# A two-layer graph and feed-forward kernel: the first feed-forward encoder and experts from fp32r parts

### What does this kernel compute?

```python
x = x + L0_gnn(layernorm(x))         # x @ W.T + bias, W scattered from 21250 edges
x = x + L0_ffn(layernorm(x))         # below
x = x + L1_gnn(layernorm(x))         # GCN over 21250 edges, 1024 x 1024 weights
x = x + L1_ffn(layernorm(x))         # gated FFN, weights in 4 bits

def L0_ffn(x):
    flat = sigmoid(x @ enc_W + enc_b)                      # 1250 x 256
    cont = flat @ s2c_W + s2c_b                            # 1250 x 64
    logits = tanh(cont @ rW1 + rb1) @ rW2 + rb2            # 1250 x 8
    w, topi = top_k(softmax(logits), 2)                    # w / w.sum()
    h = relu(einsum('nm,emh->enh', cont, We1) + be1)       # 8 experts, 64 -> 128
    expert_out = einsum('enh,ehm->enm', h, We2) + be2      # 128 -> 64
    moe = gated sum of the two chosen experts              # 1250 x 64
    spikes = sigmoid(moe @ c2s_W + c2s_b)                  # 1250 x 256
    return layernorm(sigmoid(spikes @ dec_W + dec_b)) * ln_g + ln_b
```

### What was edited?

The encoder's weights and its turned input, and `cont`, are kept as high and low fp32r parts. The encoder sums three products (`PARTS`) for each 128 rows of the contraction. For router and experts `cont` is computed twice, on lanes 0 to 63 and 64 to 127, and the weights stand on 128 lanes as high part above and remainder below, so that one product with the high part of `cont` covers two of the terms, and a second one on 64 lanes adds the low part of `cont`. The weights are loaded (some twice) and split in the prologue. Transposes of `xn2` go to four banks (`Y[0]`, `Y[1]`, `TR[0]`, `TR[1]`). Buffers share memory: `xT2_high` with `hT`, `xT2_low` with `xn1`, `routT`, `contT_low` and `moeT` with `flatT`, `experts_high` with `dec`.

```diff
...
@@ -159,13 +160,23 @@
             B = [psum(nc, banks, f"B{i}", [128, 3 * 512]) for i in range(2)]
             TP = [psum(nc, banks, f"TP{i}", [128, 512]) for i in range(2)]
 
+        dec_at = aligned_base(nc)
         dec = sb(nc, ctx, "dec", [P, 2, D])
-        hT = sb(nc, ctx, "hT", [128, EX, PAIR])
+        hT_at = aligned_base(nc)
+        hT = sb(nc, ctx, "hT", [128, 2 * D])[:, 0:EX * PAIR].rearrange("p (e n) -> p e n", e=EX)
         xn2 = sb(nc, ctx, "xn2", [P, 2, D])
-        xT2 = sb(nc, ctx, "xT2", [128, KD, PAIR])
-        flatT = sb(nc, ctx, "flatT", [128, 2, PAIR])
-        contT = sb(nc, ctx, "contT", [M1, PAIR])
-        routT = sb(nc, ctx, "routT", [M1, PAIR])
+
+
+        xT2 = [nc.alloc_sbuf_tensor_at(n, [128, KD, PAIR], F32R, offset=at)
+               for n, at in (("xT2_high", hT_at), ("xT2_low", xn1_at))]
+        flat_at = aligned_base(nc)
+        flatT = sb(nc, ctx, "flatT", [128, 512])[:, 0:2 * PAIR].rearrange("p (c n) -> p c n", c=2)
+
+
+        routT = nc.alloc_sbuf_tensor_at("routT", [M1, PAIR], F32, offset=flat_at)
+        contT_low = nc.alloc_sbuf_tensor_at("contT_low", [M1, PAIR], F32R, offset=flat_at + 1024)
+        moeT = nc.alloc_sbuf_tensor_at("moeT", [M1, PAIR], F32, offset=flat_at + 1024)
+        contT_high = sb(nc, ctx, "contT_high", [128, PAIR], F32R)
         logits = sb(nc, ctx, "logits", [P, 2, EX])
         top8 = sb(nc, ctx, "top8", [P, 2, EX])
         top_i = sb(nc, ctx, "top_i", [P, 2, EX], U32)
@@ -187,29 +198,35 @@
 
         with ExitStack() as freed:
             assert aligned_base(nc) >= block_at
-            encW = sb(nc, freed, "encW", [128, KD, H1])
-            s2cW = sb(nc, freed, "s2cW", [128, 2, M1])
-            rW1s = sb(nc, freed, "rW1s", [M1, M1])
+            enc_at = aligned_base(nc)
+            encW = [sb(nc, freed, n, [128, KD, H1], F32R) for n in ("encW_low", "encW_high")][::-1]
+            enc_raw = nc.alloc_sbuf_tensor_at("enc_raw", [128, KD, H1], F32, offset=enc_at)
+            s2cW = sb(nc, freed, "s2cW", [128, 2, 2 * M1])
             rW2s = sb(nc, freed, "rW2s", [M1, EX])
-            We1s = sb(nc, freed, "We1s", [M1, EX, 128])
+            experts_at = aligned_base(nc)
+
+
+            experts = sb(nc, freed, "experts", [128, EX * 128 + M1], F32R)
+            experts_raw = nc.alloc_sbuf_tensor_at("experts_raw", [128, EX * 128 + M1], F32, offset=experts_at)
+            experts_high = nc.alloc_sbuf_tensor_at("experts_high", [128, EX * 128 + M1], F32R, offset=dec_at)
             We2s = sb(nc, freed, "We2s", [128, EX, M1])
             c2sW = sb(nc, freed, "c2sW", [M1, H1])
             encb = sb(nc, freed, "encb", [128, 2])
-            s2cb = sb(nc, freed, "s2cb", [M1, 1])
+            s2cb = sb(nc, freed, "s2cb", [128, 1])
             rb1s = sb(nc, freed, "rb1s", [M1, 1])
             be1s = sb(nc, freed, "be1s", [128, EX])
             c2sb = sb(nc, freed, "c2sb", [128, 2])
             rb2r = sb(nc, freed, "rb2r", [P, EX])
             be2r = sb(nc, freed, "be2r", [P, EX * M1])
         CT = nc.alloc_sbuf_tensor_at("CT", [P, CHUNKS, TILES, 128], I16, offset=room_at + CT_AT)
-        early = [nc.alloc_sbuf_tensor_at(f"early{n}", [P, AHEAD_TILES, 128], F32R, offset=room_at + EARLY_AT + 4096 * n)
-                 for n in range(4)]
+        early = [nc.alloc_sbuf_tensor_at(f"early{n}", [P, AHEAD_TILES, 128], F32R, offset=at)
+                 for n, at in enumerate((room_at + EARLY_AT, hT_at, room_at + EARLY_AT + 4096, hT_at + 4096))]
         early_high, early_low = early[0:2], early[2:4]
         early_values = [xn2[:, n, :].rearrange("p (i d) -> p i d", d=128) for n in range(2)]
         ahead_high, ahead_low = ahead
         ahead_value = nc.alloc_sbuf_tensor_at("ahead_value", [P, TILES, 128], F32, offset=room_at + W1H_AT + 2 * STAGE)
-        assert EARLY_AT + 4 * 4096 <= turned_at + 2 * 4 * KD * PAIR - room_at
-        mixed, moe, moeT, spikT = dec[:, :, 0:EX * M1], dec[:, :, EX * M1:EX * M1 + M1], contT, flatT
+        assert EARLY_AT + 2 * 4096 <= turned_at + 2 * 4 * KD * PAIR - room_at
+        mixed, moe, spikT = dec[:, :, 0:EX * M1], dec[:, :, EX * M1:EX * M1 + M1], flatT
         Y = [psum(nc, ctx, f"Y{i}", [128, 512]) for i in range(2)]
         DP = [psum(nc, ctx, f"DP{i}", [128, 512]) for i in range(2)]
         F = [psum(nc, ctx, f"F{i}", [128, 512]) for i in range(2)]
...
@@ -281,6 +299,9 @@
 
         def is_first(p):
             return isinstance(p, int) and p == 0
+
+        def xn2_bank(j):
+            return (*Y, *TR)[j]
 
         block = ctx.enter_context(nc.Block())
 
@@ -310,15 +331,16 @@
             def row(v, n):
                 return v.rearrange("(a n) -> a n", a=1).broadcast_to([P, n])
 
-            load(encW[:, :, :], enc_W.rearrange("(k p) m -> p k m", p=128))
+            load(enc_raw[:, :, :], enc_W.rearrange("(k p) m -> p k m", p=128))
+            for at in (0, M1):
+                load(experts_raw[at:at + M1, 0:EX * 128].rearrange("m (e h) -> m e h", e=EX), We1.rearrange("e m h -> m e h"))
+                load(experts_raw[at:at + M1, EX * 128:EX * 128 + M1], rW1)
+                load(s2cW[:, :, at:at + M1], s2c_W.rearrange("(k p) m -> p k m", p=128))
+                load(s2cb[at:at + M1, :], s2c_b.rearrange("(p a) -> p a", a=1), True)
             load(encb[:, :], enc_b.rearrange("(c p) -> p c", p=128), True)
-            load(s2cW[:, :, :], s2c_W.rearrange("(k p) m -> p k m", p=128))
-            load(s2cb[:, :], s2c_b.rearrange("(p a) -> p a", a=1), True)
-            load(rW1s[:, :], rW1)
             load(rb1s[:, :], rb1.rearrange("(p a) -> p a", a=1), True)
             load(rW2s[:, :], rW2)
             load(rb2r[:, :], row(rb2, EX))
-            load(We1s[:, :, :], We1.rearrange("e m h -> m e h"))
             load(be1s[:, :], be1.rearrange("e h -> h e"), True)
             load(We2s[:, :, :], We2.rearrange("e h m -> h e m"))
             load(be2r[:, :], row(be2.rearrange("e m -> (e m)"), EX * M1))
@@ -595,6 +617,8 @@
                 xn = (xn1, xn2)[k - 1]
                 if meanwhile is not None:
                     meanwhile()
+                if k == 1 and not isinstance(p, int):
+                    wait_at(dve, f_ready, 12 * p - 11)
                 if not is_first(p):
                     wait_at(dve, tr_ready[k - 1], 4 * p)
                 wait_at(dve, rstd_ready[k - 1], p + 1)
@@ -628,11 +652,20 @@
 
             def evacuate_xn2(p):
 
-                wait_at(dve, f_ready, 12 * p + 1)
                 for j in range(4):
-                    wait_at(dve, tr_ready[1], 4 * p + j + 1)
-                    dve.tensor_copy(xT2[:, 2 * j:2 * j + 2, :].rearrange("p a n -> p (a n)"),
-                                    Y[j % 2][:, 0:2 * PAIR]).then_inc(tr_free[1], 1)
+                    high, low = (t[:, 2 * j:2 * j + 2, :].rearrange("p a n -> p (a n)") for t in xT2)
+                    wait_at(dve, xn2_high, 4 * p + j + 1)
+                    dve.tensor_tensor(low, xn2_bank(j)[:, 0:2 * PAIR], high.bitcast(F32), ALU.subtract
+                                      ).then_inc(tr_free[1], 1)
+
+            def split_weights():
+
+                dve.wait_ge(split_high, 1)
+                dve.tensor_tensor(encW[1][:, :, :], enc_raw[:, :, :], encW[0][:, :, :].bitcast(F32), ALU.subtract
+                                  ).then_inc(weights_split, 1)
+                dve.wait_ge(split_high, 3)
+                dve.tensor_tensor(experts[M1:128, :], experts_raw[M1:128, :], experts_high[M1:128, :].bitcast(F32),
+                                  ALU.subtract).then_inc(weights_split, 1)
 
             first_step = Steps(dve, steps_first, 0)
             for b in range(5):
@@ -665,6 +698,8 @@
                 normalise(step, 1, 1)
                 for part in range(4):
                     add_gnn(0, part)
+                    if part == 2:
+                        split_weights()
                 added(0)
                 normalise(step, 0, 2, lambda: remainder_xn1(1, (0, 1)))
                 remainder_xn1(1, (2, 3))
@@ -714,6 +749,10 @@
                 dve.wait_ge(x_later, 16 * (TILES - EARLY))
                 if n is not None:
                     add_gnn(n, 0)
+                f = computed(p, 1)
+                wait_at(dve, cont_high, p + 1)
+                dve.scalar_tensor_tensor(contT_low[:, :], f[0:M1, 0:PAIR], s2cb[0:M1, :], contT_high[0:M1, :].bitcast(F32),
+                                         ALU.add, ALU.subtract).then_inc(f_done[1], 1)
                 if m is not None:
                     normalise(step, m, 1)
                 if n is not None:
@@ -916,9 +955,11 @@
                 for j in banks:
 
 
-                    if j >= 2 or (k == 1 and not is_first(p)):
-                        wait_at(pe, tr_free[k - 1], 4 * p + j - 1)
-                    bank = (TR, Y)[k - 1][j % 2]
+                    if k == 1 and (j >= 2 or not is_first(p)):
+                        wait_at(pe, tr_free[0], 4 * p + j - 1)
+                    if k == 2 and j >= 2:
```

(44 more changed lines are left out.)

### Where does the old version spend its time?

How to read it: one execution, slowest core, us unless ns; L and a number is a source line. 1 busy time by engine, 2 the same in 40 slices (tenths; PEclk the granted TensorE clock), 3 DMA queues, 4 the chain that set the end, 5 groups by cost and what they waited for, 6 DMA issues and landing times. The chain is left out here.

```text
span 874.9 us, 13241 instructions
## 1 busy us (share of the span) xinstructions
PE 770.4 (88%) x4007; PEld 579.8 (66%) x4008; DVE 601.5 (69%) x1197; ACT 314.2 (36%) x496; POOL 181.2 (21%) x185
## 2 busy tenths in 40 slices
PE   3887787889899999999997999999999489998396
PEld 1443343457676777867674878887777389898275
DVE  8998989863457668484665641466999755948664
ACT  0999798331223212122146636320000132234210
POOL 0244334304322303230210101001444100310000
PEclk9999999899999999999976999999999889999699
DMA  1455554453300000000120005030000002000032
GB/s 39 86 82 103 115 110 68 64 139 86 126 1 1 0 0 0 0 0 1 49 98 0 1 1 216 1 145 1 0 0 0 1 1 73 1 1 2 3 118 114
DMA packets 24168, 40.42 MB, mean 46 GB/s; under 512 B 7532, under 2 KB 14281, under 8 KB 24127
## 3 DMA queue, kind: packets, MB, share of 16 engines
q1 hardware_dynamic: 19105, 26.17, 8.9%
q0 software_dynamic: 3072, 8.39, 7.0%
q10 hardware_dynamic: 1950, 5.33, 1.9%
HBM read 23.18 MB, written 8.33 MB: 36 GB/s over the span
## 5 line engine op out<-in xcount | busy, mean ns | idle before, releaser
L847 PE MATMUL B<-right,left 125*128 (+2 forms) x417 | 92.9, 360 | 21.3 <-DVE right L518 16.0
L394 POOL DMA_DIRECT2D totals<-block_out x64 | 57.0, 1065 | 115.6 <-DMA totals<-block_out 64.1
L847 PEld LDWEIGHTS B<-right,left 125*128 (+1 forms) x417 | 37.8, 101 | 59.9 <-issue 27.2
L518 DVE TENSOR_SCALAR right<-iota_h,record 125x1250 f16 (+1 forms) x139 | 75.5, 543 | 0.0
L611 DVE TENSOR_TENSOR X<-Y,X 125x512 f32 (+1 forms) x20 | 13.8, 691 | 77.0 <-PE Y L940 75.9
L940 PE MATMUL Y<-WT_high,xT_high 128*125 128x512 f32 x160 | 65.9, 412 | 0.0
L940 PE MATMUL Y<-WT_low,xT_high 128*125 128x512 f32 x160 | 63.1, 394 | 0.0
L940 PE MATMUL Y<-WT_high,xT_low 128*125 128x512 f32 x160 | 62.9, 393 | 0.0
L366 POOL TENSOR_TENSOR rstd<-veps,mhalf 125x2 f32<-125x2 f32 x20 | 19.7, 987 | 203.0 <-DVE veps L581 202.9
L847 PE MATMUL B<-right_odd,left_odd 125*128 125x512 bf16 (+1 forms) x192 | 41.5, 353 | 12.4 <-ACT block_out L1122 6.7
L1115 ACT ACTIVATE counts<-B 32x1250 f32<-32x1250 f32 x32 | 38.6, 1207 | 15.9 <-PE B L871 10.6
(11 more groups left out here) (287 smaller groups left out, 2006.3 us busy)
## 6 DMA issues: line engine op xcount, KB each, us to landing
totals<-block_out POOLq DMA_DIRECT2D x64, 128.0 KB, 4.1
out<-X SPq DMA_DIRECT2D x20, 250.0 KB
w1raw<-in_L_gnn_W SPq DMA_DIRECT2D x4, 1024.0 KB, 8.8
ct_dram<-ct_stage ACTq DMA_DIRECT2D x10, 312.5 KB
X<-in_x SPq DMA_DIRECT2D x6, 500.0 KB
X<-in_x ACTq DMA_DIRECT2D x4, 500.0 KB
CT<-ct_dram SPq DMA_DIRECT2D x2, 937.5 KB
GU<-in_L_ffn_w_gate SPq DMA_DIRECT2D x1, 1536.0 KB, 6.4
```

The lines of the kernel that those rows point to most:

```text
L394: pool.dma_start(totals[lanes, par], block_out[32 * part - 32:32 * part, q], accum_op=ALU.add).then_inc(added_up[par][q], 16)
L518: return dve.tensor_scalar(right[odd][:, slot, :].rearrange("p a d -> p (a d)"), iota_h[0:P, 0:N], record[:, bass.ds(t, 1), 1:2].rearrange ...
L847: ins = pe.matmul(out[:, at:at + size], lhs, right[odd][:, slot, at:at + size].rearrange("p a d -> p (a d)"), start=start, stop=stop)
```

### What were the times without the change?

| | us |
|---|---|
| measured, median of 3 | 877.9 |
| profiled execution, its own time | 876.8 |
| span of its trace | 874.9 |
| TensorE matmul busy | 770.4 (88%) |
| VectorE busy | 601.5 (69%) |
| ScalarE busy | 314.2 (36%) |

### Faster or slower?

The edit cost 1.6% of the run time.

The changed kernel takes 890.35 us (median of four runs, 887.22 to 892.61); the kernel before, run beside it, takes 876.26 (871.0 to 879.39). The ratio is 1.0164, with a 95% interval of 1.0103 to 1.0226: the change costs about 14 us. The forecast was 875.5 us, between 868 and 883.5. The profiled execution of the changed kernel spans 890.7 us.

A forecast was written before the change was run, and what follows sets the result against it. TensorE was taken to set the pace in layer 0. Savings of 18 us over five pairs, less 4.2 and 2.8 for the remainder, leave 11; less 9 for the prologue, 2 us faster: 875.5 us, between 868 and 883.5.

The forecast's parts named there:

- Experts and router: Layer 0, each pair: 18 records kept, falling from 0.217 to 0.117 us each, 1.8 us less.
- The encoder: Layer 0, each pair: 48 fp32r products in about 5.6 us replace 32 records in 6.93 us, 1.3 less.
- Transposes into four banks: Layer 0: transposes no longer wait for VectorE's copies, 2.7 us over five pairs, 0.5 us each.
- The remainder of `cont` in pairs 1 to 3: VectorE runs it behind the previous pair's norms, about 1.4 us later than TensorE wants it: 1.4 us charged per pair.
- The remainder of `cont` in the last pair: The router waits on nothing else, so most of the last pair's gain is lost: 2.8 us charged.
- The prologue: Weight splitting delays pair 0's fourth sum; statistics start 8 us later, TensorE may restart at half clock: 9 us charged.
- The doubled loads: Prologue: twice the expert weight loads may delay the counts store, 3 us more in the slow case ending near 884 us.

The follow-up runs named there:

- all three edits: Changed kernel with 128 rows in both products, weight roundings ahead of the store wait, and the last pair's remainder ahead of pair 3's statistics: 866.28 us, ratio 0.9903.

### Why was the prediction wrong?

The main cause: the experts' and the router's products alternate between 128 and 64 contraction rows (the rows that a product sums over), and at every switch the next product starts 0.31 us after the last instead of 0.117. With both products over 128 rows, and nothing else altered, the kernel took 876.6 us and not 890.4, a ratio to the kernel before of 0.9993 (0.9967 to 1.0020).

- **Experts and router, the step that failed.** The prediction took the spacing of fp32r products of the last layer, 0.117 us, for all 18 products of `cont` in a pair, and expected 1.8 us less per pair. Those of the last layer all have 128 rows. Here every second one has 64, and the spacing was 0.31. At full clock the two groups of the second pair took 5.3 us where the float32 records took 4.3, so 1.0 more; with 128 rows in both they took 2.6, so 1.7 less. The error is 2.8 us a pair at full clock. With 64 rows in both products the spacing was 0.117 as well, so neither the 64 rows nor the accumulation costs it, but the switch: about 0.2 us each. The kernel before already showed this price where its graph products over 128 rows meet its experts over 64 (0.33 us between starts in place of 0.23). In the changed kernel each weight load starts together with its own product, so it is no longer hidden behind the product before. The page "TensorEngine Tiling (Array Packing)" of the Trainium skill, section "Key Properties", says that changing the tiling mode drains TensorE; if 64 contraction rows count as another mode than 128, the spacings here agree with it.
- **The clock with it.** In two of the four pairs the granted clock fell to half (1.2 GHz) within the stretch from router to the second router layer, after TensorE had run the alternating products for some 3 us, while the matmul records counted it as fully busy. The stretches of the changed kernel, with length, matmul busy time, records, clock, DMA share and GB/s:

```profile
248.00:250.00 2.00, 2.00 (x10) 1.00 0.00 0
250.00:252.00 2.00, 2.00 (x8) 0.94 0.00 0
252.00:254.00 2.00, 2.00 (x7) 0.50 0.00 0
254.00:256.00 2.00, 2.00 (x7) 0.71 0.00 0
```

  Those two pairs took 10.6 us for that stretch, the others 9.1: 1.5 us each. In the traces with the alternating products and another edit it fell in one pair of four. With 128 rows in both products the clock in 250 to 256 us was 1.00, and the stretch took 6.1 to 6.2 us in all four. In the last pair, which ran its experts at half clock, the products started 0.50 apart and the stretch took 8.7 us; with 128 rows in both it took 4.7.
- **The encoder.** The prediction was 48 products in 5.6 us in place of 6.93, so 1.3 less. To the next graph product they took 5.7 us in place of 6.6, 0.9 less: the spacing of 0.118 was right, but the 6.93 us hold the whole length of the last record, and the float32 records start 0.211 us apart and not 0.217.
- **Transposes into four banks.** Expected 0.5 a pair. The waits at this point fell from 2.7 us to 1.2 (VectorE's new remainders), so 0.3 a pair.
- **The remainder of `cont` in pairs 1 to 3.** The charge was 1.4 us each; TensorE waited 1.23, 0.93 and not at all, since VectorE is indeed late behind the norms of the pair before. The mechanism was right, and the charge of 4.2 us twice too large.
- **The remainder of `cont` in the last pair.** The charge was 2.8 us. TensorE waited 4.98 us, because four statistics of pair 3 (2.47 us) and a new value of `x` (2.48 us) stand ahead of it on VectorE. Moving that one instruction ahead of the statistics brought the wait to 2.06 and the last pair from 47.5 to 44.2 us in the trace.
- **The prologue.** The charge was 9 us; it cost 6.7 in the trace. The roundings did begin only when a store of counts had landed, and the fourth sum of pair 0 stood behind them on VectorE; the clock was at 0.50 from 228 to 234 us, as feared. But the store landed at 218.85 us and not at 221.93, so the statistics behind that sum began 5.0 us later than before and not 8. The doubled loads did not delay that store. Moving only the roundings ahead of the wait gave 885.1 us, 5.2 less.

With 128 rows in both products the rest of the sum can be held against the traces. Four pairs: forecast 10.2 us less, measured 9.8 (207.7 to 197.9). Last pair: forecast 0.8 less, measured 0.5 more (40.6 to 41.1). Prologue: forecast 9 more, measured 6.8. Together that is 2.5 us less against a forecast of 2, but the agreement is luck in part. The errors of last pair and prologue stand against each other. So do terms within the four pairs: the charge for the remainder was 2.0 us too high, while TensorE waited 3.3 us more for the gated sum of the experts, which the prediction left out. It also left out that the products of `s2c_W`, widened from 64 to 128 columns, and what follows them to the next graph product take 0.66 us in place of 0.99. The time itself neither shows nor rules out a gain of 2 us (ratio 0.9993, 0.9967 to 1.0020). Nearly all of the miss of 14.9 us is the price of the switches, 13.8 us. With the prologue and the last pair mended as well the kernel takes 866.3 us, a ratio of 0.990.

### What carries over to other kernels?

Take the spacing of a product from rows with the same contraction rows as its neighbours, not only the same columns and type, and look at the borders between groups of different row counts. If a product over 64 rows stands between products over 128, widen it to 128, since a product here costs the same for either; here the added rows held a fourth, small term, and rows of zeros were not run. Look for a load of weights that starts with its own matmul record: TensorE then shows as busy and starts fewer products. One-off work in a prologue cost 0.2 us when it stood in a wait that is there anyway, and 6.7 us when it stood behind one (time from transposes to encoder). And a shorter wait is not yet a shorter kernel: with all three edits the last pair kept 1.0 of 3.3 us, as its next products then ran at half clock.

### What did the runs show of the hardware that was not expected?

- fp32r products of 250 columns start 0.117 us apart when all have 128 rows or all have 64, and 0.31 us apart when 128 and 64 alternate; at half clock 0.21 (128 rows) and 0.50. A single switch makes two starts late, by 0.1 us each.
- The granted clock fell from 1.00 to 0.50 in a stretch in which matmul records cover all the time but fewer products start: 10 and 8 records in the two 2 us slices up to the fall, where 12 and 12 stood in the kernel with 128 rows in both, whose clock stayed at 1.00. It did so in some pairs and not in others with the same program.
